# Zero fill of a dense matrix from ACT's DMA queue instead of the sync engine's

**Profiler page.** The page is one execution under the profiler, slowest core; times in us unless marked ns, Lnnn a source line. Parts: engine busy times, 40 slices in busy tenths (PEclk is TensorE's granted clock), DMA queues, the critical chain, the costliest instruction groups (busy, mean ns, idle before and its releaser), DMA issues. The chain is left out here.

```text
span 3818.5 us, 65105 instructions
## 1 busy us (share of the span) xinstructions
PE 3145.0 (82%) x17339; PEld 2183.0 (57%) x17339; DVE 1988.1 (52%) x6084; ACT 1129.8 (30%) x3628; POOL 1716.9 (45%) x1715
## 2 busy tenths in 40 slices
PE   5677777777669699999999999966777765989897
PEld 3566666666554355555555555535555553888887
DVE  5789999999820000000000000027999975777776
ACT  2333333333210000000000000037888854333333
POOL 4457777777577000000000000026777762777774
PEclk8666666666679799999999999977778876999999
DMA  9964444444247675576557556624333312445553
GB/s 303 357 200 116 120 114 118 117 115 119 58 172 242 225 279 190 194 271 220 192 206 286 185 199 257 229 73 99 75 77 76 77 46 87 133 135 138 138 138 102
DMA packets 279319, 618.44 MB, mean 162 GB/s; under 512 B 111517, under 2 KB 196307, under 8 KB 250880
## 3 DMA queue, kind: packets, MB, share of 16 engines
q1 hardware_dynamic: 195920, 448.75, 34.1%
q0 software_dynamic: 80480, 166.61, 16.4%
q10 hardware_dynamic: 2848, 2.29, 0.2%
HBM read 557.59 MB, written 59.88 MB: 162 GB/s over the span
## 5 line engine op out<-in xcount | busy, mean ns | idle before, releaser
L1464 PE MATMUL prop_p_h<-prop_ring,all_acc 128*128 128x448 f32 (+1 forms) x2520 | 954.5, 539 | 9.8 <-DMA prop_ring<-scratch_A 9.8
L1464 PEld LDWEIGHTS prop_p_h<-prop_ring,all_acc 128*128 128x128 f32 x2520 | 476.7, 190 | 468.7 <-issue 458.2
L1513 DVE SCALAR_TENSOR_TENSOR all_acc<-prop_p_h,all_acc 128x448 f32<-128x448 f32 (+1 forms) x70 | 43.5, 622 | 1168.2 <-PE prop_p_h L1464 1163.4
L1677 PE MATMUL tp_p_sum<-tp_pick,tp_msg 128*128 128x128 f32 x4160 | 491.1, 278 | 71.8 <-DVE tp_msg L1632 71.8
L378 POOL COPY fin_w_row<-all_ident 128x128 f32<-128x128 f32 x1 | 0.3, 287 | 1213.3 <-POOLq L66 1213.3
L922 POOL DMA_INDIRECT attn_gat<-scratch_kv_rows,all_index x416 | 412.9, 992 | 252.1 <-issue 167.4
L1677 PEld LDWEIGHTS tp_p_sum<-tp_pick,tp_msg 128*128 128x128 f32 x4160 | 473.3, 192 | 90.0 <-issue 77.9
L1581 POOL DMA_INDIRECT tp_gat<-scratch_tp_rows,all_index x416 | 421.9, 1014 | 142.5 <-issue 105.4
L782 POOL DMA_INDIRECT scratch_A<-matrix_add,matrix_to x416 | 407.6, 980 | 155.5 <-issue 117.6
L922 POOL DMA_INDIRECT gat_gat<-scratch_xw_rows,all_index x416 | 406.4, 977 | 151.6 <-issue 127.3
L1543 ACT COPY all_acc<-prop_p_t 128x512 f32<-128x512 f32 (+1 forms) x70 | 37.8, 540 | 1359.8 <-PE prop_p_t L1440 1359.8
(11 more groups left out here) (251 smaller groups left out, 4955.1 us busy)
## 6 DMA issues: line engine op xcount, KB each, us to landing
prop_ring<-scratch_A SPq DMA_DIRECT2D x180, 1600.0 KB, 8.1
scratch_A<-fill_zeros SPq DMA_DIRECT2D x25, 1600.0 KB
attn_win<-scratch_q_rows SPq DMA_DIRECT2D x416, 64.0 KB
attn_key_row<-scratch_key SPq DMA_DIRECT2D x104, 256.0 KB
prop_kept<-scratch_A SPq DMA_DIRECT2D x8, 1600.0 KB, 17.1
attn_gat<-scratch_kv_rows,all_index POOLq DMA_INDIRECT x416
scratch_A<-matrix_add,matrix_to POOLq DMA_INDIRECT x416
gat_gat<-scratch_xw_rows,all_index POOLq DMA_INDIRECT x416
```

Source lines behind the costliest of these rows:

```text
L1464: last = nc.tensor.matmul(p_chunk[n], h[:, k, :], rows[:, a:z], start=k == 0, stop=ends)
L1513: nc.vector.scalar_tensor_tensor(ht[:, a:z], p_chunk[n], 1.0 - ALPHA, x01[:, a:z], ALU.mult, ALU.add).then_inc(evacuated, 1)
L1677: last = nc.tensor.matmul(p_sum[b % 2][:, t, :], msg[b % 2][:, t, k, :], pick[b][:, t, :], start=k == 0, stop=k == 4)
```

**Timings so far.**

- median of 3 runs: 3817.33 us (3813.01 to 3817.47)
- the profiled execution: 3820.21 us, span 3818.5 us
- busy in the span: PE 3145.0 us, DVE 1988.1 us, ACT 1129.8 us, POOL 1716.9 us
- transfers `scratch_A<-fill_zeros`: 25 of 1600 KB and one of 1300 KB, all issued by SP
- window loads, key loads: 416 of 64 KB, 104 of 256 KB, all issued by SP
- DMA share in the first six of 40 slices of the span (tenths): 9 9 6 4 4 4

**Task.**

```python
def _L0_gnn_ref(X, rows, cols, W_in, b_in, Wq, bq, Wk, bk, Wv, bv):      # layer 0: attention over edges
    h = X @ W_in + b_in
    q = (h @ Wq + bq).reshape(N, DH, NH) * DH ** (-0.5)
    k = (h @ Wk + bk).reshape(N, DH, NH)
    v = (h @ Wv + bv).reshape(N, DH, NH)
    score = jnp.einsum('edh,edh->eh', q[rows], k[cols])
    p = jnp.exp(score - segment_max(score, rows)[rows])
    attn = p / segment_sum(p, rows)[rows]
    return segment_sum(attn[:, None, :] * v[cols], rows).reshape(N, H)
...
def body(_, h):                                                          # layer 1: ten propagation steps
    return (1.0 - ALPHA) * _spmm(edge_index, edge_vals, h, N_NODES) + ALPHA * x
...
x = _layernorm(x + _L0_gnn_ref(x, src, dst, ...))
x = _layernorm(x + _L1_gnn_ref(x, edge_index, edge_weight))
x = _layernorm(x + _L2_gnn_ref(x, edge_index, edge_weight, ...))         # graph attention
x = _layernorm(x + _L3_gnn_ref(x, edge_index, edge_attr_9, ...))         # tensor product
```

**Change tried.** ACT issues the fills: two in the preparation once the zeros are written, four more after its activations there, one at the end of each of its attention slots, starting in the three slots that run ahead. Up to four are under way instead of two. GpSimd waits on the four fill counters itself, in place of a count that the sync engine passed on, and the first scatters stand one ring (four slots) earlier in its order. The sync engine's loop of loads is no longer unrolled beyond its first turn.

```diff
--- before.py
+++ after.py
@@ -160,8 +160,6 @@
             sp.dma_start(group_bases[:], d.group_bases).then_inc(loaded, 16)
             sp.wait_ge(zeroed, 2)
             sp.dma_start(d.brk[EP:EP + 1].rearrange("(p r) -> p r", p=1), end[:]).then_inc(kept, 16)
-            fill_unit(sp, d, c, 0)
-            fill_unit(sp, d, c, 1)
             sp.wait_ge(brk_ready, 1)
             sp.dma_start(d.brk[0:EP].rearrange("(p c) -> p c", p=P), brk[:]).then_inc(kept, 16)
             sp.wait_ge(key_ready, 1)
@@ -171,8 +169,6 @@
                 for table, a, z in ((d.q_rows, 0, D), (d.kv_rows, D, 3 * D)):
                     sp.dma_start(table[q * Q * P:(q + 1) * Q * P, :].rearrange("(t p) f -> p t f", p=P),
                                  rows[q % 2][:, :, a:z]).then_inc(stored[q % 2], 16)
-                if q + 2 < FIRST_FILLS:
-                    fill_unit(sp, d, c, q + 2)
             sp.wait_ge(loaded, LOADS + 16)
             sp.wait_ge(kept, 16 * 3)
             for b in two:
@@ -188,6 +184,9 @@
                 act.dma_start(w_qkv[:, n * D:(n + 1) * D], matrix).then_inc(weights, 16)
                 act.dma_start(b_qkv[:, n * D:(n + 1) * D], bc(bias, 0, P)).then_inc(weights, 16)
             act.dma_start(c.x[:, 2 * Q:TX, :], x_tiles[:, 2 * Q:TX, :]).then_inc(x_in[1], 16)
+            act.wait_ge(zeroed, 2)
+            fill_unit(act, d, c, 0)
+            fill_unit(act, d, c, 1)
             act.wait_ge(weights, 16 * 8)
             for q in range(QUADS):
                 b = q % 2
@@ -199,6 +198,8 @@
                 if q >= 2:
                     act.wait_ge(multiplied, (q - 1) * Q)
                 nc.scalar.activation(ht[b][:], p_ht[b][:], ACT.Identity, bias=b_in[:]).then_inc(ht_ready, 1)
+                if q + 2 < FIRST_FILLS:
+                    fill_unit(act, d, c, q + 2)
 
         @block.tensor
         def _(pe):
@@ -335,19 +336,25 @@
             chain(nc.vector.tensor_copy(c.need[:], need_f[:]))
 
 
-def fill_unit(sp, d, c, n):
-
-
-
-
-    if n >= 2:
-        sp.wait_ge(c.fill_done[n % 2], 16 * (n // 2))
-        sp.sem_inc(c.filled, 1)
+FILL_RING = 4
+
+
+def fill_unit(engine, d, c, n):
+
+    done = c.fill_done[n % FILL_RING]
+    if n >= FILL_RING:
+        engine.wait_ge(done, 16 * (n // FILL_RING))
     if n == 0:
-        sp.dma_start(d.A[NC * NC:TRASH].rearrange("(p r) -> p r", p=NG), c.zeros[0:NG, :]).then_inc(c.fill_done[0], 16)
+        engine.dma_start(d.A[NC * NC:TRASH].rearrange("(p r) -> p r", p=NG), c.zeros[0:NG, :]).then_inc(done, 16)
     else:
         rows = d.A[(n - 1) * (P * NC):n * (P * NC)].rearrange("(p r) -> p r", p=P)
-        sp.dma_start(rows, c.zeros[:]).then_inc(c.fill_done[n % 2], 16)
+        engine.dma_start(rows, c.zeros[:]).then_inc(done, 16)
+
+
+def wait_filled(engine, c, units):
+
+    for n in range(units - FILL_RING, units):
+        engine.wait_ge(c.fill_done[n % FILL_RING], 16 * (n // FILL_RING + 1))
 
 
 U = 32
@@ -723,14 +730,13 @@
             dve.wait_ge(applied, QUADS)
 
 
-def pipeline(engine, slot, ahead, behind=0):
+def pipeline(engine, slot, ahead, behind=0, first=1):
 
 
 
 
 
     assert behind <= RING
-    first = 1
     last = (NG - ahead) // RING
     for g in range(-ahead, first * RING):
         slot(g // RING, g % RING)
@@ -759,13 +765,12 @@
 
 def scattered_by(slot):
 
-
-
-
-    late = FILLS - FIRST_FILLS + 1
+    if slot < 1:
+        return 0
+    late = FILLS - FIRST_FILLS - 2
     if slot <= late:
-        return 2 * ((slot + RING - 1) // RING)
-    begun = 2 * ((late + RING - 1) // RING)
+        return 2 * ((slot + 2 * RING - 1) // RING)
+    begun = 2 * ((late + 2 * RING - 1) // RING)
     return begun + (2 * BESIDE_GATHERS - begun) * (slot - late) // (NG - 1 - late)
 
 
@@ -856,6 +861,7 @@
              "copied", "probs", "messages", "summed", "done"))
         joined, asked, given, chained, fetched = (s.sem(n) for n in ("joined", "asked", "given", "chained", "fetched"))
         EARLY = 8
+        AHEAD = 3
         STARTS = 3 + (2 if dots else 0) + (2 if scatter else 0)
         pattern = "p t (d h) -> p t d h" if dots else "p t (h d) -> p t h d"
         block = s.block()
@@ -892,25 +898,16 @@
                         brk_in[part], 16)
 
             load_breaks(0, 0, EARLY * P + 1)
-            unrolled = -(-(FILLS - FIRST_FILLS) // RING) if scatter else 1
-            for turn in range(unrolled):
+            for b in ring:
+                load(0, b)
+                if b == 2:
+                    load_breaks(1, EARLY * P + 1, T * P + 1)
+            with sp.Fori(1, NG // RING) as turn:
                 for b in ring:
                     load(turn, b)
-                    if turn * RING + b == 2:
-                        load_breaks(1, EARLY * P + 1, T * P + 1)
-                    if scatter and FIRST_FILLS + turn * RING + b < FILLS:
-                        fill_unit(sp, d, c, FIRST_FILLS + turn * RING + b)
-            if scatter:
-                for n in (FILLS, FILLS + 1):
-                    sp.wait_ge(c.fill_done[n % 2], 16 * (n // 2))
-                    sp.sem_inc(c.filled, 1)
-            with sp.Fori(unrolled, NG // RING) as turn:
-                for b in ring:
-                    load(turn, b)
 
         @block.gpsimd
         def _(pool):
-            AHEAD = 3
             issued = 0
             for g in range(-AHEAD, NG):
                 ahead, b = g + AHEAD, (g + AHEAD) % RING
@@ -926,7 +923,7 @@
                 while scatter and issued < scattered_by(g):
                     part, half = issued // 2, issued % 2
                     if half == 0:
-                        pool.wait_ge(c.filled, min(1 + (part + 1) * G, FILLS))
+                        wait_filled(pool, c, min(1 + (part + 1) * G, FILLS))
                         pool.wait_ge(targets, part + 1)
                         pool.wait_ge(sums, part + 1)
                     scatter_half(pool, d, c, part, half)
@@ -1015,8 +1012,10 @@
                 for k, stage in order:
                     if stage and inside(*later(turn, b, k)):
                         stage(*later(turn, b, k))
-
-            pipeline(act, slot, 3)
+                if scatter and isinstance(turn, int) and FIRST_FILLS + AHEAD + turn * RING + b < FILLS:
+                    fill_unit(act, d, c, FIRST_FILLS + AHEAD + turn * RING + b)
+
+            pipeline(act, slot, AHEAD, first=-(-(FILLS - FIRST_FILLS - AHEAD) // RING) if scatter else 1)
             act.wait_ge(asked, 1)
             nc.scalar.activation(factor[:], ref[:], ACT.Exp).then_inc(given, 1)
 
@@ -1761,8 +1760,7 @@
             c.to, c.add = matrix.sb("to", [P, NG * G], I32), matrix.sb("add", [P, NG * G])
             c.scattered = [matrix.sem(f"scattered{b}") for b in range(RING)]
             c.landed = matrix.sem("landed")
-            c.fill_done = [matrix.sem(f"fill_done{b}") for b in range(2)]
-            c.filled = matrix.sem("filled")
+            c.fill_done = [matrix.sem(f"fill_done{b}") for b in range(FILL_RING)]
             with Stage(nc, "fill") as filling:
                 c.zeros = filling.sb("zeros", [P, NC])
                 begin(nc, d, c)
```

**Forecast.** VectorE was taken to bound steady attention, but to wait for key rows in the first four slots. The sum was 3817 - 17 + 3 = 3803 us, 8 times in 10 between 3788 and 3816 us.

**Effect.** Run time stayed within half a per cent, up by 0.21%.

The kernel became slower: 3824.25 us median of 19 runs (3821.38 to 3829.4) against 3816.91 us of the kernel before (19 runs), a ratio of 1.0021 with a 95% interval of 1.0015 to 1.0028. The profiled execution took 3823.47 us, span 3821.7 us.

The account below looks back on a forecast made before the run.

Parts of the forecast that it names:

- Both terms of the sum: First quarter millisecond: some 17 us less waiting for key rows in attention, against 3 us more in the preparation.
- That the loads overtake the fills: Sync engine's queue: key and window loads no longer wait behind 1.6 MB fills but share the DMA engines with them.
- the wait before the first slot, which was to stay: Start of attention: the 8.51 us wait stays for the most part, since a load after the barrier must still land.
- That 17 of 22.5 us of waits go: First attention slots: of VectorE's key-row waits beyond the first, 22.5 us, three quarters, some 17 us, go.
- That the preparation loses 3 us: Preparation: the first two fills now start beside its input loads, at an estimated cost of 3 us.
- That ACT may stand still at the fills, 3830 us: Attention: ACT loses 1.5 us at each of 20 fills, 30 us, giving 3830 us; slower by over 0.2% had 0.11.
- the lag passed through the later stages: After the first slots: VectorE goes on at its own pace, and later stages only start earlier.

**Why the prediction was wrong.**

I predicted 3803 us, 14 us faster; the kernel became 0.21% slower, 3824.25 against 3816.91 us. Both terms of the sum failed: the attention's waits for key rows fell by 0.3 us in place of 17, and the preparation lost 9.4 us in place of 3.

**The main cause.** The preparation became 9.4 us longer (attention begins on VectorE at 72.94 in place of 63.55 us), and the waits at the start of attention, 30.7 in place of 31.0 us, gave nothing back. ACT issues four fills of 1.6 MB between 20 and 31 us on a queue of its own, and the DMA engines take packets of the two queues in turn: from 27 to 39 us 404 packets of fills carried 4.62 MB and 468 packets of the sync engine's queue, the stores of breaks, keys and rows, 0.40 MB. So the first rows landed 20.2 us after their issue, and VectorE, which needs their buffer, stood still for 14.27 us, where it had waited 6.3 us in all for the rows' buffers before. When the fills were through, at 45 us, the rest of the rows was made and stored with DMA at about 0.5, and the time was not made up. With the six fills of the preparation alone put back on the sync engine's queue, the kernel took 1.0003 times the time of before (0.9993 to 1.0012); with the attention's twenty alone put back, 1.0014 times (1.0004 to 1.0023), with a wait of 14.44 us in the preparation. The start of the seventh attention slot on VectorE adds up both halves: it came 8.1 us later than before with the whole change, 1.7 us later with the preparation's fills put back and 8.6 us later with the attention's put back, each within the interval of the measured time.

The Trainium skill says in DMA: Bandwidth & Descriptors, section Queues, rings and completion order, that each DMA engine goes round the queues that have work for it packet by packet. The trace agrees: with the preparation's fills cut into packets of 3.2 KB, 991 packets went on ACT's queue and 986 on the sync engine's in 10 us.

**That the loads overtake the fills.** This is the step that failed. I took a second queue to mean that a small transfer no longer waits for a large one. It does not wait behind it, but it shares with it packet by packet, and packets of 0.5 to 1.7 KB beside packets of 12.8 KB get a small part of the bytes. In attention the wait before the first slot, which was to stay, went from 8.51 to 16.38 us for that reason: with the attention's fills begun five slots later it was 7.45 us. The two short waits that the change removed (3.72 and 4.88 us) were paid for there. With those later fills the long waits of VectorE in the first slots came to 22.2 us in place of 31.0, which made up for a preparation 10.7 us longer, and the kernel took 0.9999 times the time of before (0.9989 to 1.0008).

**That 17 of 22.5 us of waits go.** I put the waits of the second to fourth slot down to the fills, since they stood on the same queue. (I wrote that the first slot's load stands behind a fill too; attention's first fill is issued after it.) The largest, 13.86 us, is for a load that stands behind a fill and, ahead of that, four transfers of 768 KB, the breaks, on the sync engine's own queue. It was 14.32 us after the change. With the breaks issued one slot later it moved one slot too (12.28 us); with no fill in flight a wait of 14.78 us was still there, for a gather, while the breaks went through. Of the 22.5 us, 8.1 went and 14.32 stayed; the first wait grew by 7.9. The waits' sum was 31.0 us before and 30.7 after: the term of 17 us was 0.3.

**That the preparation loses 3 us.** Right in sign, a third of its size. I priced the two fills beside the input loads, where hardly anything was lost (VectorE's first rows at 24.28 in place of 24.47 us), and left out the four that ACT issues from 20 us on, which meet the stores.

**That ACT may stand still at the fills, 3830 us.** The way that I named to the other side did not happen: ACT's issue of a fill took 0.3 to 0.4 us from 15.6 us on, and no wait of ACT for a fill is in the trace. Its first fill took 8.84 us to issue, in a stretch that was not on the path. The time came near that figure for another reason.

**What held.** Steady attention is unchanged, VectorE 93.09 and 92.88 of 100 us, and the lag passed through the later stages much as it was: 8.1 us at the seventh slot, 6.7 after the layer norm that follows attention, 7.3 in the whole.

**What stays open.** Shorter packets of the fills brought the first store in sooner (9.74 us of wait) and the second later (4.75 us), with about the same sum and 1.0017 times the time of before: packets in turn explain which transfer waits, while that the sum comes from fills in flight beside the stores at all is argued, not shown. Issued two activations later on ACT's queue, at nearly the times of before, the fills cost the preparation 4.5 us in place of 9.4, so about half of the loss is their early issue; whether the rest is the queue or the number under way (up to four in place of two) was not tried apart. The kernel still took 1.0018 times the time of before then (1.0008 to 1.0027), an interval that holds 4.5 us as well as 7. The preparation's fills put back and the attention's begun later were not tried together; from the two runs I estimate a preparation 1.2 us longer (64.71 - 63.55) and waits 8.8 us shorter (31.0 - 22.2), so some 8 us faster than before.

**What to carry to other kernels.**

A transfer on a queue of its own does not stand aside for the others: on the full DMA engines here it took its turn packet by packet, so a background transfer of long rows held back the foreground transfers of short ones. Put it where the foreground has nothing to land, or keep it between the foreground transfers on one queue, where the order is yours. Read a gain in one stage and a loss in another where they meet: here the start of the first undisturbed slot showed what the time alone could not tell from noise. And before a wait for a load is put down to a neighbour on its queue, read what else stands ahead of it: here it was the 3 MB of breaks.

**What the runs showed of the hardware.**

- Beside packets of 12.8 KB a queue of packets of 0.5 to 1.7 KB moved 39 packets per us, beside packets of 3.2 KB one of 0.5 and 1 KB moved 99, alone 395.
- Issuing a transfer can take long while earlier ones are in flight: in the changed kernel one store of 512 KB held the sync engine 12.69 us, where the median of these stores is 0.51 us, and the first fill held ACT 8.84 us, where the sync engine had needed 0.31 us for it later in the preparation. The zeros had been written 2.4 us before that fill's issue; what held it no run shows.
- The breaks, in packets of 24.6 KB, moved 2.16 MB in 12 us, 180 GB/s, at 0.90 of the engines' time; fills and stores reached 384 GB/s from 30 to 45 us in the kernel before, at a share of 1.03.
